# GpSimd's look-ups and gathers of the first two experts in another order, and VectorE's statistics and inner products with them

## What was changed

No instruction is added or taken away, and ScalarE's, TensorE's and the DMA queue's lists stay as they are. In GpSimd's list gathers (1, 1) and (0, 1) go behind gather (2, 0); follow (0, 3), follow (1, 2), gather (0, 2) and follow (1, 3) go behind x2_inverse(0, 3); and x2_inverse (1, 0) and (1, 2) change places with their neighbours. In VectorE's list r_low(7) goes behind normalize(1, 3), moments of expert 1, first_inner(2) and normalize(1, 2) and (1, 3) go forward, and turned_low(0, 3) goes behind normalize(1, 0).

```diff
@@ GpSimd
             gather(1, 0)
             h_low(3, 0)
             h_low(3, 1)
-            gather(1, 1)
-            gather(0, 1)
             follow(2, 0)
             x2_inverse(0, 1)
             follow(2, 1)
-            follow(0, 3)
             gather(2, 0)
-            gather(0, 2)
-            follow(1, 2)
+            gather(1, 1)
+            gather(0, 1)
             r_low(4)
             x2_inverse(0, 2)
             follow(3, 0)
             follow(3, 1)
             gather(3, 0)
-            follow(1, 3)
             gather(3, 1)
             gather(2, 1)
             x2_inverse(0, 3)
+            follow(0, 3)
+            follow(1, 2)
+            gather(0, 2)
+            follow(1, 3)
+            x2_inverse(1, 0)
             gather(1, 2)
             follow(2, 2)
-            x2_inverse(1, 0)
+            x2_inverse(1, 2)
             follow(2, 3)
             follow(3, 2)
-            x2_inverse(1, 2)
             gather(2, 2)
             gather(3, 2)
             x2_inverse(2, 0)
@@ VectorE
             turned_low(0, 2)
             first_inner_low(0)
             first_inner(1)
-            r_low(7)
             x2_stats(0, 3)
             x2_moments(0, 3)
             x2_stats(1, 0)
             x2_stats(1, 1)
             normalize(0, 3)
+            x2_moments(1, 0)
+            x2_moments(1, 1)
             first_inner_low(1)
-            x2_moments(1, 0)
-            turned_low(0, 3)
             x2_stats(1, 2)
-            x2_moments(1, 1)
             x2_stats(1, 3)
             x2_moments(1, 2)
+            x2_moments(1, 3)
+            first_inner(2)
             normalize(1, 0)
+            turned_low(0, 3)
             normalize(1, 1)
             output(0, 0)
-            x2_moments(1, 3)
+            normalize(1, 2)
+            normalize(1, 3)
+            r_low(7)
             x2_stats(2, 0)
             x2_moments(2, 0)
-            first_inner(2)
-            normalize(1, 2)
-            normalize(1, 3)
             x2_stats(2, 1)
             turned_low(1, 0)
             turned_low(1, 1)
```

## The program it belongs to

```python
e = leaky_relu(attn_self[:, :, None] + attn_neigh[:, None, :])
e = e + MASK_VAL * (1.0 - adj)[None, :, :]          # MASK_VAL = -1e10, adj = layernorm(x)
out = elu(softmax(e) @ feat + b)                    # two such layers
...
x = x + attention(ctx_512, layernorm(x))
x4 = layernorm(x).reshape(B, G, E, H)
gate, up = split(einsum('bgeh,ehd->bged', x4, gate_up_proj))
x = x + einsum('bgei,eih->bgeh', silu(gate) * up, down_proj).reshape(B, N, H)
```

## Where the time went without the edit

| what | before |
|---|---|
| time of the profiled execution, its span | 211.72 us, 209.8 us |
| PE (TensorE) busy | 202.8 us, 97% |
| DVE (VectorE) busy | 148.4 us, 71% |
| POOL (GpSimd) busy | 104.8 us, 50% |
| ACT (ScalarE) busy | 99.8 us, 48% |
| PE's waits in all | 3.0 us: ones L796 1.5, xn L1299 0.9, first_sil L1313 0.6 |
| share of PE in the chain that ended last | 85% |
| granted TensorE clock, mean | 1.0 |

### Its profile

How to read it: one execution, slowest core, us unless ns; L and a number is a source line. 1 busy time by engine, 2 the same in 40 slices (tenths; PEclk the granted TensorE clock), 3 DMA queues, 4 the chain that set the end, 5 groups by cost and what they waited for, 6 DMA issues and landing times.

```text
span 209.8 us, 2742 instructions
## 1 busy us (share of the span) xinstructions
PE 202.8 (97%) x890; PEld 159.2 (76%) x890; DVE 148.4 (71%) x298; ACT 99.8 (48%) x157; POOL 104.8 (50%) x82
## 2 busy tenths in 40 slices
PE   7999999999999999889999999999999999999992
PEld 3468677786888788678888888888888888888881
DVE  0599999989799664899867988863575652832733
ACT  3899999969856453123180323641553420132100
POOL 2000599676866678785769270648041035238300
PEclk9999999999999999999999999999999999999999
DMA  6999949365784904929999189752514754530106
GB/s 209 404 420 413 420 87 289 54 187 185 114 199 88 243 1 62 131 60 251 312 294 296 19 244 355 285 204 86 191 73 102 303 116 184 124 130 0 50 0 206
DMA packets 15201, 38.77 MB, mean 185 GB/s; under 512 B 2768, under 2 KB 2768, under 8 KB 14160
## 3 DMA queue, kind: packets, MB, share of 16 engines
q1 hardware_dynamic: 11936, 34.10, 47.3%
q0 software_dynamic: 2816, 4.20, 13.4%
q10 hardware_dynamic: 432, 0.27, 0.5%
HBM read 30.16 MB, written 8.40 MB: 184 GB/s over the span
## 4 chain that ended last, share of the span: by engine, by line
PE 85%; DMA 7%; DVE 3%; POOL 2%; issue 2%; ACT 0%; POOLq 0%; DVEq 0%
PE bank L1713 31%; PE bank L1649 21%; PE bank L1727 16%; PE bank L1641 7%; DMA f_table<-f_row 3%; PE bank L1700 3%; PE bank L1674 3%; PE bank L1663 3%; DMA x_sb<-y_table,ff_row 2%; PE bank L1753 2%; DMA ff_row<-f_table,f_row 2%; DVE x2stat L1286 1%; POOL x_sb L832 1%; DVE x_sb L1340 1%; PE bank L1689 1%
## 5 line engine op out<-in xcount | busy, mean ns | idle before, releaser
L1713 PE MATMUL bank<-acts,ring 128*128 128x512 f32 x288 | 67.8, 391 | 0.0
L1713 PEld LDWEIGHTS bank<-acts,ring 128*128 128x128 f32 x288 | 53.7, 188 | 11.0
L1649 PE MATMUL bank<-wide,acts 128*128 128x512 f32 x192 | 48.1, 405 | 0.0
L807 POOL TENSOR_TENSOR ring<-ring_raw,ring 128x1024 fp32r<-128x1024 f32 x13 | 32.5, 2509 | 28.4 <-ACT ring L938 19.4
L1649 PEld LDWEIGHTS bank<-wide,acts 128*128 128x128 f32 x192 | 35.7, 188 | 11.0 <-issue 3.2
L1727 PE MATMUL bank<-ring,wide 128*128 128x512 f32 x144 | 34.1, 391 | 0.0
L832 POOL DMA_INDIRECT x_sb<-y_table,ff_row x16 | 27.0, 1686 | 12.5 <-DMA y_table<-val 3.8
L1727 PEld LDWEIGHTS bank<-ring,wide 128*128 128x128 f32 x144 | 26.8, 188 | 5.5
L938 ACT CAST ring<-ring_raw 128x1024 fp32r<-128x1024 f32 x24 | 25.0, 1052 | 7.3 <-DMA ring_raw<-in_gate_up_t 5.3
L1674 PE MATMUL bank<-ring,first_xnT 128*128 128x512 f32 x96 | 23.4, 394 | 0.0
L813 POOL TENSOR_TENSOR acts<-hexp,acts 128x512 fp32r<-128x512 f32 x8 | 10.9, 1443 | 20.9 <-ACT acts L962 20.9
(11 more groups left out here) (85 smaller groups left out, 236.3 us busy)
## 6 DMA issues: line engine op xcount, KB each, us to landing
ring_raw<-in_gate_up_t SPq DMA_DIRECT2D x16, 512.0 KB, 6.2
x_sb<-in_x SPq DMA_DIRECT2D x4, 1024.0 KB, 12.8
ring_raw<-in_down_t SPq DMA_DIRECT2D x8, 512.0 KB, 6.8
y_table<-val SPq DMA_DIRECT2D x16, 256.0 KB, 4.8
out<-x_sb SPq DMA_DIRECT2D x16, 256.0 KB, 4.0
val<-in_x SPq DMA_DIRECT2D x4, 1024.0 KB
ctxT<-in_ctx_t SPq DMA_DIRECT2D x4, 256.0 KB, 6.0
wide_raw<-in_W_t SPq DMA_DIRECT2D x2, 512.0 KB, 6.3
```

Of the source, the lines that this page charges most:

```text
L807: nc.gpsimd.tensor_tensor(ring[:, r % RING, LO, :], ring_raw[:, r % RING, LO, :], ring[:, r % RING, HI, :].bitcast(F32), ALU.subtract).the ...
L1649: last = nc.tensor.matmul(bank[Y_BANK[n]][:, :], hT[:, b % 2, c, w, t * P:(t + 1) * P], W1p[:, c, v, :], start=False, stop=(c == KC - 1 an ...
L1713: last = nc.tensor.matmul(bank[(UP_BANK if half else GATE_BANK)[KC * e + c]][:, :], ring[:, r % RING, w, col:col + P], xnT[:, (e - 1) % 2, ...
```

## Expected

TensorE was taken to bound the kernel. gate(1,0) starting 4.2 us late, including first_gate(3)'s 3.5, was taken as 3.8 for overlapping issue time: 212.2 + 3.8 = 216.0 us, range 213.6 to 217.4.

## On the chip

The kernel now needs 2.5% more time.

The changed kernel takes 218.22 us (median of 4 runs, 217.31 to 222.79) against 212.75 us before: a ratio of 1.025 (95% interval 1.017 to 1.033). Medians here are over all executions, while the ratios leave out the few slow ones, as the one of 222.79 us.

What follows compares the result with a forecast made beforehand.

Steps and rivals of the forecast that it cites:

- TensorE bounds the kernel and a delay before 98 us is paid in full: TensorE from 97.79 us: waits follow almost without a break, so a late start is paid fully; better order returns at most 1.5 us.
- the turned low part of expert 0's fourth batch now waits for GpSimd's power and starts first_gate(3) at 92.6 us: turned_low(0,3) on VectorE, behind normalize(1,0) and x2_inverse(1,0) ending at 91.3: first_gate(3) at 92.6 instead of 89.08, 3.5 late.
- The case against: GpSimd reaches x2_inverse(1,0) by about 88, two old waits vanish: 211.5 us; within 1% 0.12, faster by over 1% 0.03.
- gate(1, 0) starts near 102.0, 4.2 us late, the first delay included: TensorE's gate(1,0) needs four turned_low(1, b), done on VectorE at 101.8; starts near 102.0 instead of 97.79, 4.2 late.
- the first delay: At first_gate(3) on TensorE: start 3.5 us late through turned_low(0,3); included in gate(1,0)'s 4.2, not added to it.
- the 3.8 us of the sum: Delay taken for the whole kernel: 3.8 instead of gate(1,0)'s 4.2, since some issue time may overlap; 212.2 + 3.8 = 216.0 us.
- nothing more comes behind gate(1, 0): After gate(1,0) on TensorE: the sum has no further delay, only the 3.8 us taken from gate(1,0)'s 4.2.
- an earlier first_inner(2) and earlier statistics return only waits that the delay swallows: Before gate(1,0): first_inner(2) and expert 1's statistics come earlier, returning only the 0.6 us waits that the delay swallows anyway.

## Looking back

### Why the prediction was wrong in its size

The main cause is GpSimd's new list: by itself it costs 5.6% (222.58 us), VectorE's new list by itself 1.3% (213.82 us), both together 2.5% (218.22 against 212.75 us), in a second set of runs 1.5% (215.09 against 212.24). It makes two things late that TensorE waits for: the power for normalize(1, 0), which delays gate(1, 0) by 3.5 us, and the gather of batch 2 of expert 2, which adds 3.2 us at turn_xn(2, 0). The prediction had the first of them. It said slower, 216.0 us with a range of 213.6 to 217.4. The side was right; the first set lies above the range, the second within it, and that second one by luck in part, as the fifth point says.

- **That TensorE bounds the kernel and a delay before 98 us is paid in full.** This held. In the trace of the first set the last output is 6.7 us late, as late as turn_xn(2, 0) was (6.65); in that of the second 4.0 (209.92 against 205.95), as late as gate(1, 0) (3.9).
- **That the turned low part of expert 0's fourth batch now waits for GpSimd's power and starts first_gate(3) at 92.6 us.** It started at 92.52. Three look-ups and a gather in the queue ahead of a power of 0.8 us add up as their rows say. With two of the look-ups moved away it started at 90.13. The case against, that GpSimd comes to this power by 88 us, did not occur: it came at 90.37.
- **That gate(1, 0) starts near 102.0, 4.2 us late, the first delay included.** It started at 101.28, 3.5 late. This was 0.7 us too much, and the 3.8 us of the sum, which allowed for overlap, was close.
- **That nothing more comes behind gate(1, 0).** This is the step that failed: the sum ended there. The same queue issues the gather for batch 2 of expert 2 at 99.90 us instead of 93.15, because its look-up went out 6.3 us later and two more look-ups and a power stand between. VectorE has the statistics of that gather, the low part of a weight tile (1.21) and a maximum (2.28) ahead of normalize(2, 0), and TensorE waited 2.88 us for it. The missing term is 3.2 us, 6.65 less 3.49. With only normalize(2, 0) put ahead of these statistics the wait at turn_xn(2, 0) was gone in the trace; the kernel took 215.90 us, a ratio of 1.019, which this set of runs can't tell from the change's 1.025. I read the order of VectorE up to the turned lows of expert 1 and priced the GpSimd queue up to there, not up to the next tile that both feed.
- **That nothing is said of how long a gather takes to land.** The sum has only what its issue costs GpSimd. From issue to statistics this gather took 7.3 us before, 8.6 us in the first set's trace and 5.0 us in the second's, where no wait at turn_xn(2, 0) was left. Three 512 KB weight loads followed it by 0.6 us in the first and by 2.2 us in the second; they wait for TensorE, which in the second was 1.4 us later, as its clock had fallen behind the first wait. So the second set comes near the forecast with the missing term hidden by a slower TensorE, which the prediction did not have. With the loads held back until the gather had landed, it took 4.9 us instead of 9.4 with the turned low part of expert 0's fourth batch back at its old place, and 4.8 us instead of 9.6 with GpSimd's list alone, whose ratio fell from 1.056 to 1.029. These loads are not the only thing that slows a gather: in the kernel before with the loads held it took 7.2 us. The page "DMA: Bandwidth & Descriptors" of the Trainium skill, section "SWDGE vs HWDGE vs iDMA", says that transfers issued from GpSimd and from SyncE go to different queues inside the same engines, which serve them in turn; these gathers, slower beside the loads, agree.
- **That an earlier first_inner(2) and earlier statistics return only waits that the delay swallows.** This held as far as the trace shows: the two waits of 0.6 us are gone, and the time rose.

Open is how much of the 3.1 us between the two sets is this mechanism. It rests on one trace of each. Of the second set, five of six executions had a mean granted clock of 0.987 to 0.989, as the traced one with its slow stretch at 92 us; three of the four of the first had 0.995 to 1.0. That fits, but no trace shows the gather in the others. Nor was the whole change run with its loads held. Open too is why the kernel was slower still with the turned low part of expert 0's fourth batch back in its old place (219.35 us where the whole change beside it took 215.09). The loads then came with the gather, which fits, but holding them moved its ratio only from 1.031 to 1.027, with intervals that overlap. A rival in the same traces was not tested by itself: when VectorE's low part of a weight tile met GpSimd's, it took 2.20 us (GpSimd's list alone), 3.39 us (turned low part back) and 3.77 us (normalize(2, 0) ahead) instead of 1.21, and holding the loads took this meeting away as well.

### What to carry to other kernels

When a queue of look-ups and gathers is put in another order, follow each item that now comes later to its consumer, and then to everything that stands behind this consumer in its engine's list; go on until the shift is smaller than the slack, not only to the first wait. Ask of every transfer that moves which large loads it will now meet, and whether those loads are released by the very engine that waits for it: such a loop can make a local gain a loss. And measure a change whose size hangs on such a meeting in more than one set of runs, since 1.5% and 2.5% here came from the same kernel. Where two engines can do the same elementwise work, look whether a shift makes them do it at the same time.

### What the runs showed of the hardware

A gather of 128 rows of 2 KB, added in SBUF, took 4.8 to 5.6 us from issue to the statistics that waited for it where no load of 512 KB or more was issued from 3.7 us ahead of it to 2.2 us behind it, and 8.6 to 9.6 us with three 512 KB loads issued from 0.2 us before it to 0.7 us after it. One issued 1.0 us after the last of these loads took 9.3 us (103.88 to 113.22). With a load of 1 MB issued 1.2 us ahead it took 7.2 and 7.3 us. From 104 to 106 us the DMA share with the whole change was 1.04 in the first set's trace and 1.05 in the second's, where the gather landed at 104.69, 3.8 us sooner. So a full DMA share alone doesn't say who was slowed.

A low part of a weight tile (a subtraction of 128x1024) takes VectorE 1.21 us and GpSimd 2.40 when neither meets the other. When VectorE began its own 0.08 us after GpSimd had begun, VectorE took 3.77 us and GpSimd 2.76; when VectorE began 0.01 us before GpSimd (109.09 and 109.10, the whole change), VectorE kept its 1.21 us and GpSimd took 3.40.

The granted clock fell behind one wait and not behind another of the same length. After the wait of 2.5 us at first_gate(3) it was 1.00 in the first set's trace and about 0.5, the 1.2 GHz level, for part of 92 to 96 us in the second's, where twelve matmuls took 4.41 us instead of 2.99. During a wait of 6.3 us (GpSimd's list alone) it fell, to 0.65 in the stretch from 110 to 112 us and 0.50 from 112 to 116 us. The page "TensorE: Matmul & The Clock Gate" of the Trainium skill, section "Part 1: The HAM clock gate (the "warmup" mystery)", says that the window in which the gate looks at the engine runs freely and isn't reset when a kernel starts, so that the point of a change varies; two outcomes of one wait agree with that. What was not expected is that of these two traces the one with the slower clock is the faster run: its loads came 1.4 us later, and the gather ahead of them landed sooner.
